# Sixteen items a chunk with their sums on ScalarE instead of twelve, in a bilinear interaction kernel

**Trace summary.** One profiled execution on the slowest core, in us unless ns is written; L12 is line 12 of the kernel. 1 busy time (PEld: TensorE's weight loads), 2 busy tenths in 40 slices (PEclk: granted clock), 3 DMA queues, 4 the chain that ended last, 5 costly groups with the idle time before them and its releaser, 6 DMA issues.

```text
span 773.8 us, 20751 instructions
## 1 busy us (share of the span) xinstructions
PE 720.1 (93%) x7600; PEld 474.2 (61%) x7600; DVE 650.5 (84%) x605; ACT 501.4 (65%) x3281; POOL 492.3 (64%) x518
## 2 busy tenths in 40 slices
PE   0268999999999999999999999999999999989997
PEld 0235666566666666666656666666666666656885
DVE  3657999799989998999899999999999999995311
ACT  3445776677747784867486758766777667684542
POOL 7777777777777777777777777777777774000000
PEclk9969999999999999999999999999999999999999
DMA  7731232222222223221422123122312221350100
GB/s 228 225 99 41 46 70 54 67 57 69 55 69 57 55 53 84 57 54 41 96 57 55 43 70 81 43 55 55 91 34 68 56 71 44 84 204 16 55 0 1
DMA packets 50333, 53.42 MB, mean 69 GB/s; under 512 B 16436, under 2 KB 37428, under 8 KB 50232
## 3 DMA queue, kind: packets, MB, share of 16 engines
q1 hardware_dynamic: 33848, 35.29, 15.8%
q0 software_dynamic: 16384, 16.81, 11.2%
HBM read 31.07 MB, written 4.33 MB: 46 GB/s over the span
## 4 chain that ended last, share of the span: by engine, by line
PE 74%; POOL 13%; issue 6%; DMA 3%; DVE 3%; ACT 1%; SPq 0%; DVEq 0%
PE t_ps L508 32%; PE z_ps L522 21%; POOL landing L455 8%; PE t_ps L498 8%; POOL nat L455 4%; PE x_ps L478 4%; PE t_ps L557 2%; DVE product L737 2%; PE t_ps L559 2%; PE t_ps L558 2%; DMA landing<-tbl,ids_sb 2%; DMA w_raw<-w 1%; PE t_ps L573 1%; PE t_ps L572 1%; PE t_ps L571 1%
## 5 line engine op out<-in xcount | busy, mean ns | idle before, releaser
L737 DVE TENSOR_TENSOR product<-t_ps,xt 128x1024 f32<-128x1024 f32 x368 | 432.6, 1215 | 36.7 <-PE t_ps L508 36.7
L455 POOL DMA_INDIRECT landing<-tbl,ids_sb x384 | 367.1, 956 | 117.0 <-issue 115.2
L619 ACT ACTIVATE product<-product 128x64 f32<-128x64 f32 x1536 | 368.2, 246 | 49.6 <-DVE product L737 45.1
L619 ACT ACTIVATION_READ_ACCUMULATOR product<-product 128x1 f32 x1536 | 293.8, 191 | 0.0
L508 PE MATMUL t_ps<-x_hi,k_hi 64*128 64x256 f32 x1600 | 247.9, 306 | 10.5 <-DVE x_lo L703 8.0
L508 PEld LDWEIGHTS t_ps<-x_hi,k_hi 64*128 64x128 f32 x1600 | 153.2, 188 | 158.2 <-DVE product L737 108.8
L508 PE MATMUL t_ps<-x_hi,k_lo 64*128 64x256 f32 x1600 | 227.6, 281 | 0.0
L508 PE MATMUL t_ps<-x_lo,k_hi 64*128 64x256 f32 x1600 | 227.4, 280 | 0.0
L522 PE MATMUL z_ps<-product,selector 128*32 128x512 f32 x1600 | 216.6, 614 | 0.5 <-DVE product L737 0.5
L508 PEld LDWEIGHTS t_ps<-x_hi,k_lo 64*128 64x128 f32 x1600 | 154.5, 189 | 2.4
L508 PEld LDWEIGHTS t_ps<-x_lo,k_hi 64*128 64x128 f32 x1600 | 154.0, 188 | 0.0
(11 more groups left out here) (45 smaller groups left out, 416.8 us busy)
## 6 DMA issues: line engine op xcount, KB each, us to landing
xe<-xt SPq DMA_DIRECT2D x128, 64.0 KB
xe<-xt SPq DMA_DIRECT2D x64, 128.0 KB
k_raw<-kern SPq DMA_DIRECT2D x15, 512.0 KB, 4.5
landing<-tbl,ids_sb POOLq DMA_INDIRECT x384
z_scratch<-z_stage SPq DMA_DIRECT2D x16, 256.0 KB
z_raw<-z_scratch SPq DMA_DIRECT2D x4, 1024.0 KB, 11.0
nat<-tbl,ids_sb POOLq DMA_INDIRECT x128, 2.5
z_scratch<-dense_t SPq DMA_DIRECT2D x64, 2.0 KB
```

The source lines that it names most:

```text
L455: pool.indirect_dma_start(out=to[:, t, a, :], out_offset=None, in_=tables[f][:, :], in_offset=bass.IndirectOffsetOnAxis(ap=ids_sb[:, c * T ...
L619: last = act.activation(place, place, ACT.Copy, accum_out=z_nat[:, t, block % 2, row:row + 1])
L737: dve.tensor_tensor(out, t, x, op=ALU.mult).then_inc(products_done, 1)
```

**Old kernel.**

| of the profile before | value |
|---|---|
| profiled execution, its own time | 775.47 us |
| its span | 773.8 us |
| TensorE busy (matmul) | 720.1 us |
| VectorE busy | 650.5 us |
| ScalarE busy | 501.4 us |
| GpSimd busy | 492.3 us |
| transposed sums added to the bank (L532), first and last of 8 chunks | 134.0 and 701.2 us |
| TensorE's waits for gathers of the first two fours, and of later fours | 28.5 and 7.8 us |

**Task.**

```python
e = jnp.stack([tbl_0[ids[:, 0]], ..., tbl_31[ids[:, 31]]], axis=1)      # 2048 x 32 x 64
z = jnp.einsum('bni,oni,bno->bn', e[:, row], kernel, e[:, col])         # 2048 x 496
h = jnp.concatenate([z, dense_ctx], axis=1)
h = jnp.maximum(h @ W_top1 + b_top1, 0.0)
h = jnp.maximum(h @ W_top2 + b_top2, 0.0)
y = h @ W_top3
```

**Patch.** Four things change. Sixteen items of a chunk are turned, two each for eight rows of the pair table, and 46 stay (23 units); there are still 62 items. The fours after the third are transposed 1 to 8 items later (FOUR_AT). ScalarE's sums of a chunk, 128 columns for each half of the batch chunk, are no longer added into the bank of sums: two transposes turn them into rows of their own, which ScalarE copies out and which are stored separately. In the first chunk VectorE's splits of eight of the sixteen parts of the matrices, and of the fours, read one of their two operands from PSUM; for the matrices ScalarE first copies the rounded part into a PSUM slot, and the first item waits for these eight splits. The dense inputs are stored once, at the start, with one DMA for each 512 rows.

```diff
-NAT_AT = {2: (4, 8), 3: (12, 17), 4: (21, 26), 5: (31, 36), 6: (41, 45), 7: (50, 54)}
+NAT_AT = {4: (4, 8), 6: (11, 15), 8: (19, 23), 10: (27, 31), 12: (35, 38), 13: (42, 45), 14: (47, 50), 15: (53, 56)}
...
-FOUR_AT = (-10, -7, -4, 0, 6, 12, 22, 32)
+FOUR_AT = (-10, -7, -4, 1, 9, 17, 27, 40)
...
-K_BEHIND_FOUR = (10, 12, 14, 16)
+K_BEHIND_FOUR = (8, 11, 14, 16)
+
+K_BY_PSUM = 8
...
+def nat_rows_at(g):
+
+    return [c for c in range(CHUNKS) if g == (c * N_ITEMS + 61 if c == CHUNKS - 1 else (c + 1) * N_ITEMS + 13)]
...
             def transpose_four(c, q, turns):
...
+                if 0 < n <= FOURS:
+
+                    pe.wait_ge(lo_made, n)
+                if turns:
+                    pe.wait_ge(nat_copied, turns)
...
             def contract(g):
...
+                if g == 0:
+
+                    pe.wait_ge(k_split_done, K_BY_PSUM)
...
             def sum_unit(u):
...
-                if u % UNITS == UNITS - 1:
-                    add_nat(u // UNITS)
...
-            def add_nat(c):
-
+            def turn_nat(c, fours):
                 pe.wait_ge(nat_summed, (c + 1) * len(NAT))
-                for half in range(2):
-                    for t in range(TILES):
-                        last = pe.matmul(z_ps[:, half * CHUNK + t * P:half * CHUNK + (t + 1) * P], z_nat[:, t, half, :],
-                                         identity[:], start=False, stop=False, skip_group_check=True)
-                last.then_inc(nat_added, 1)
+                pe.wait_ge(hi_made, fours)
+                for t in range(TILES):
+                    last = pe.transpose(x_ps[:NAT_ROWS, 0, t * P:(t + 1) * P], z_nat[:, c % 2, t, :], identity[:])
+                last.then_inc(nat_turned, 1)
...
             def round_k(n):
                 act.wait_ge(k_loaded[n], 16)
-                act.activation(k_part(k_hi, n), k_part(k_raw, n), ACT.Copy)\
-                   .then_inc(k_rounded, 1)
+                act.activation(k_part(k_hi, n), k_part(k_raw, n), ACT.Copy).then_inc(k_rounded, 1)
+                if n < K_BY_PSUM:
+                    act.wait_ge(k_rounded, n + 1)
+                    if n >= T_SLOTS:
+                        act.wait_ge(k_split_done, n - T_SLOTS + 1)
+                    act.activation(k_in_psum(n), k_part(k_hi, n).bitcast(F32), ACT.Copy).then_inc(k_shown, 1)
...
+            def take_nat(c):
+                act.wait_ge(nat_turned, c + 1)
+                if c:
+                    act.wait_ge(nat_stored, 16 * c)
+                act.activation(nat_stage[:NAT_ROWS, :], x_ps[:NAT_ROWS, 0, :], ACT.Copy).then_inc(nat_copied, 1)
...
             def split_k(n):
-                dve.wait_ge(k_rounded, n + 1)
-                dve.tensor_tensor(k_part(k_lo, n), k_part(k_raw, n), k_part(k_hi, n).bitcast(F32), op=ALU.subtract)\
-                   .then_inc(k_split_done, 1)
+                if n < K_BY_PSUM:
+                    dve.wait_ge(k_shown, n + 1)
+                    hi = k_in_psum(n)
+                else:
+                    dve.wait_ge(k_rounded, n + 1)
+                    hi = k_part(k_hi, n).bitcast(F32)
+                dve.tensor_tensor(k_part(k_lo, n), k_part(k_raw, n), hi, op=ALU.subtract).then_inc(k_split_done, 1)
 
             def split_four(c, q):
                 n = c * FOURS + q
                 dve.wait_ge(hi_made, n + 1)
-                dve.tensor_tensor(x_lo[:, n % X_SLOTS], xt[:, 2 * q:2 * q + 2, :], x_hi[:, n % X_SLOTS].bitcast(F32),
+
+                x = x_ps[:] if c == 0 else xt[:, 2 * q:2 * q + 2, :]
+                dve.tensor_tensor(x_lo[:, n % X_SLOTS], x, x_hi[:, n % X_SLOTS].bitcast(F32),
                                   op=ALU.subtract).then_inc(lo_made, 1)
```

More of the change, by code:

```diff
@@ L43 @@
     a, b, p = 2 * q, 2 * q + 1, q // 2
[L44 to L48, removed]
+    first = [NAT_TWOS if m in NAT_AT else 0 for m in (a, b)]
+    at = max(first)
+    rows = [(("row", m, k), ("row", m, k + 1)) for m, k0 in zip((a, b), first) for k in range(k0, at, 2)]
+    rows += [(("row", a, k), ("row", b, k)) for k in range(at, a)]
     inner = [(("x1", p, None), ("x2", p, None))] if q % 2 else []
@@ L53 @@
 ITEMS = [item for _, item in standard]
[L54 to L58, removed]
+for place, m, t in sorted((place, m, t) for m, places in NAT_AT.items() for t, place in enumerate(places)):
+    ITEMS.insert(place, ("nat", m, t))
+FIRST_ITEM = [min([ITEMS.index(item) for r, item in standard if r >= q] + [place for m in NAT_AT if m // 2 >= q for place in NAT_AT[m]])
               for q in range(FOURS)]
@@ L113, in inner_item, with z_row, nat_row @@
     return ITEMS.index((("x1", p, None), ("x2", p, None)))
[L116 to L121, removed]
-Z_ROWS = 2 * BLOCKS
[L126 to L135, removed]
+Z_ROWS = 2 * BLOCKS
+LAST_ROWS = 2 * (UNITS - (BLOCKS - 1) * UNITS_PER_BLOCK)
+LAST_AT = (Z_ROWS - 2) * P
+NAT_ROW_AT = LAST_AT + 8 * LAST_ROWS
+NAT_ROWS = len(NAT) * NAT_FIELDS
+DENSE_AT = NAT_ROW_AT + NAT_ROWS
+assert DENSE_AT + DENSE == Z_ROWS * P and NAT_ROWS <= P
+def z_row(j, half, group, h):
+    unit, item = divmod(STANDARD.index(j), 2)
+    quarter, r = 2 * item + group, 2 * (unit % UNITS_PER_BLOCK) + h
+    if unit // UNITS_PER_BLOCK == BLOCKS - 1:
+        return LAST_AT + (2 * quarter + half) * LAST_ROWS + r
+    return (2 * (unit // UNITS_PER_BLOCK) + half) * P + 32 * quarter + r
+def nat_row(m, group, e):
+    return (2 * list(NAT_AT).index(m) + group) * NAT_FIELDS + e
 K_PARTS = -(-NS // 8)
@@ L224, in last_unit, with stores_of_block @@
     return c * UNITS + min((b + 1) * UNITS_PER_BLOCK, UNITS) - 1
+def nat_rows_at(g):
+    return [c for c in range(CHUNKS) if g == (c * N_ITEMS + 61 if c == CHUNKS - 1 else (c + 1) * N_ITEMS + 13)]
+def stores_of_block(n):
+    c, b = divmod(n, BLOCKS)
+    return (c * (BLOCKS + 3) + b + 1) + 3 * (b == BLOCKS - 1)
 def lands(n):
@@ L271, in build @@
         nat = sb("nat", [P, 2, TILES, NAT_FIELDS, D], F32, pair_phase)
-        z_nat = sb("z_nat", [P, TILES, 2, P], F32, pair_phase)
+        z_nat = sb("z_nat", [P, 2, TILES, NAT_ROWS], F32, pair_phase)
+        nat_stage = sb("nat_stage", [P, CHUNK], F32, pair_phase)
         product = sb("product", [P, PRODUCT_SLOTS, 4, CHUNK], F32, pair_phase)
@@ L314, in build @@
         nat_summed = sem("nat_summed")
-        nat_added = sem("nat_added")
+        nat_turned = sem("nat_turned")
+        nat_copied = sem("nat_copied")
+        nat_stored = sem("nat_stored")
         z_copied = sem("z_copied")
@@ L320, in build @@
         k_rounded = sem("k_rounded")
+        k_shown = sem("k_shown")
         k_split_done = sem("k_split_done")
@@ L348, in k_part, with k_in_psum @@
             return tensors[8 * n // K_STEPS][:, first:first + min(8, NS - 8 * n), :]
+        def k_in_psum(n):
+            return t_ps[:, n % T_SLOTS].rearrange("p a s n -> p (a s n)").rearrange("p (s n) -> p s n", s=8)
         def z_bank():
@@ L364, in load_k, with z_to, store_nat, store_dense @@
                              kern[n, :, :min(8, NS - 8 * n), :]).then_inc(k_loaded[n], 16)
+            def z_to(c, row, rows):
+                w, part = divmod(c, 2)
+                return z_dram[w].rearrange("b p n -> (b p) n")[row:row + rows, part * CHUNK:(part + 1) * CHUNK]
             def finish_block(c, b):
-                w, part = divmod(c, 2)
                 n = c * BLOCKS + b
                 sp.wait_ge(z_copied, n + 1)
[L370 to L376, removed]
+                if b < BLOCKS - 1:
+                    sp.dma_start(z_to(c, 2 * b * P, 2 * P).rearrange("(s p) n -> p s n", s=2), z_stage[:]).then_inc(z_stored, 16)
+                else:
+                    for i in range(4):
+                        sp.dma_start(z_to(c, LAST_AT + 2 * i * LAST_ROWS, 2 * LAST_ROWS).rearrange("(s r) n -> r s n", s=2),
+                                     z_stage[32 * i:32 * i + LAST_ROWS]).then_inc(z_stored, 16)
+            def store_nat(c):
+                sp.wait_ge(nat_copied, c + 1)
+                sp.dma_start(z_to(c, NAT_ROW_AT, NAT_ROWS), nat_stage[:NAT_ROWS]).then_inc(nat_stored, 16)
+            def store_dense():
+                for w in range(WIDES):
+                    sp.dma_start(z_dram[w].rearrange("b p n -> (b p) n")[DENSE_AT:], dense_t[:, w * WIDE:(w + 1) * WIDE])\
                       .then_inc(dense_stored, 16)
@@ L393, in load_z @@
             def load_z(w):
-                sp.wait_ge(dense_stored, 16 * DENSE * (w + 1))
+                sp.wait_ge(dense_stored, 16 * WIDES)
+                sp.wait_ge(nat_stored, 16 * 2 * (w + 1))
+                sp.wait_ge(z_stored, 16 * stores_of_block(2 * (w + 1) * BLOCKS - 1))
                 sp.dma_start(z_raw[:, w], z_dram[w].rearrange("b p n -> p b n")).then_inc(z_loaded[w], 16)
@@ L407, in _ @@
             sp.dma_start(w3_sb[:], w3.rearrange("(p m) -> p m", p=P)).then_inc(small_loaded, 16)
+            store_dense()
             for c in range(CHUNKS):
@@ L410, in _ @@
                     fill_xe(c, p)
-                    if p == 2 and c and c % 2 == 0:
```

(53 more changed lines are left out.)

**Effect.** New time over old: 1.003, so close to no change.

The changed kernel takes 780.31 us (median of 15 runs, 776.43 to 781.9) against 777.9 us before. The ratio is 1.003, with a 95% interval of 1.0017 to 1.0044: slower by 0.3%.

What follows compares the result with a forecast made beforehand. GpSimd's gathers were to bound the middle chunks at about 80.0 us. Gains of 6 us there, 4.5 in the first chunk and start, 2.5 in the last, less 3 of ScalarE stall, made 10 us: 768 us, range 760 to 777.

Steps and rivals of the forecast that it cites:

- The start and the first chunk: First chunk: about 2.5 us from units and transposes off TensorE, 2 us at the start from splits reading PSUM.
- TensorE's part of a chunk: Each chunk: two units of 0.99 us and about 0.7 us of turning saved, some 2.5 us, to 78.5 us.
- The six chunks behind the first: Chunks 1 to 6, counted from 0: fall from 81.0 to about 80.0 us each, 6 us in all.
- the one floor: Chunks 1 to 6, counted from 0: GpSimd's 64 gathers at 1.25 us need 80.0 us and get no faster.
- the stall on ScalarE's added work: Mainly from item 42 on: four more turned items add 15.3 us a chunk to ScalarE; 3 us of stall in all.
- the last chunk was to save on TensorE: Last chunk: about 2.5 us saved on TensorE, part of it lost again to ScalarE.
- The way named as the strongest to a slower kernel: Chunk ends: ScalarE's backlog delays fours' rounding, VectorE waits 2.5 us more a chunk, 785 us; chance of slower 0.10.

**Why the prediction was wrong.**

A chunk is an eighth of the batch and has 62 items. A turned item is one whose sums ScalarE makes; a four is four gathered fields that are transposed together, copied and rounded by ScalarE and then split by VectorE, which subtracts the rounded part.

The main cause of the outcome is ScalarE. A turned item takes 3.82 us of it, and in the last chunk six such items from item 42 on, five pieces of weights and layer inputs and a wait for the weights' transfer stand in one queue. The last chunk took 87.0 us instead of 83.7, and the stretch from the last multiplication to the end 77.9 us instead of 73.5: 7.7 us lost. With half of ScalarE's sums left out in the last chunk alone, the two took 84.9 and 72.5 us, 7.5 us less; with 12 turned items and all else of the change they took 85.4 and 72.5 us, and the kernel ran at 0.9919 of the time before, where the whole change ran at 1.003. A smaller part is not ScalarE's sums: in both of these runs the last chunk stayed 1.2 to 1.7 us above the 83.7, with VectorE waiting 3.3 and 3.0 us for the first piece of the weights instead of 1.3, and a granted clock of 0.50 behind that. What made this wait longer stays open.

The forecast was 10 us less. In the traces 2.8 us were won by the end of the first chunk (forecast 4.5), 2.1 us in the next six (forecast 6), and 7.7 us were lost from the start of the last chunk on (forecast 0.5).

Step by step:

- The start and the first chunk were to give 4.5 us, by units taken off TensorE and by splits that no longer lengthen gathers. The mechanism held: behind the very first, the next 20 gathers all last 0.94 to 0.95 us, and the seventeenth starts 3.6 us earlier. But only 2.8 us were left at the end of that chunk, and five more traces with the same first chunk have 1.0 to 2.7 us. With 12 turned items and the rest of the change they were 5.6 us; no run shows what the four more items cost there.
- TensorE's part of a chunk was to be 78.5 us. That was right as a floor: in a run with 7 of 8 gathers and with half of ScalarE's sums from item 42 on left out, the middle chunks took 78.6 us, with TensorE busy for 79.93 of 80 us.
- The six chunks behind the first were to fall from 81.0 to 80.0 us, which GpSimd's 64 gathers need. The 81.0 us was a mean over unlike chunks: 83.2, then 80.1, 80.1, 81.2, 80.1, 80.1, and 83.7. So five of them already ran at the gathers' pace, and they could win nothing. The 3.2 us that were won there were all in the second chunk. There TensorE had waited 1.5 us for a gather, and its granted clock was 0.57 from 150 to 154 us, which an estimate from these figures puts at another 1.7 us; after the change it waited for no gather in that chunk, and the clock was 1.00. Whether the later transposes did that or the earlier start of the chunk, no run separates. The five others got 1 us longer together.
- GpSimd's gathers were named as the one floor there. There were two at the same height. VectorE waited 2.2 us in a middle chunk for fours that ScalarE rounded late. With 7 of 8 gathers and all sums the chunks stayed at 79.9 to 80.0 us; with both relieved they fell to 78.6 us; with all gathers and the late sums halved the kernel took 786.63 us (ratio 1.0106), as the gathers then held it, at up to 82.9 us a chunk.
- The step that failed and turned the sign is the stall on ScalarE's added work: 3 us in all, against 2.5 us that the last chunk was to save on TensorE. The last chunk took 3.3 us more and the stretch behind it 4.4 us more, and nothing was saved. The mean load, 72 of 80 us, looked bearable, but the last 20 items of the last chunk hold six turned items of 3.82 us, five pieces of about 1 us and the wait for the weights. And a new wait was not counted: in the last chunk the turn stands at item 61, ahead of the last units, and needs ScalarE's last sum. TensorE stood there for 5.0 us and then ran at a granted clock of 0.50, so that two units took 3.57 us instead of twice 0.99. With that wait taken away, the stretch behind the last multiplication took 72.7 us instead of 77.9, at a clock of 1.00.
- The way named as the strongest to a slower kernel, fours that ScalarE rounds late at each chunk's end, was the right engine and the wrong place: in the middle chunks it cost hardly more than the gathers allowed, and the loss lay in the last.

**What to carry to other kernels.**

Work moved from the busiest engine to one at 70% has to be placed against that engine's densest stretch, not its mean, and above all against the last stage, where other work queues on it and nothing runs ahead to hide it. Before a saving is multiplied by a number of stages, take the length of each: those that already run at another engine's pace give nothing. And a wait that is harmless in the middle, such as for sums that are only stored, must not stand in TensorE's order ahead of the work that ends the kernel.

**What the runs showed of the hardware.**

GpSimd's gathers last 0.94 us, and in the kernel before up to 1.97 us where VectorE subtracts with both operands in SBUF. With one operand in PSUM they do not: of 20 gathers that overlapped only such splits in the changed kernel none lasted over 0.95 us, while 4 of 8 beside splits of the matrices with both operands in SBUF lasted over 1.05 us, up to 1.83. By the Trainium skill, SBUF — State Buffer, "Who interferes with whom", a VectorE instruction with at most one SBUF input, outside its 2-port modes, does not contend with GpSimd, and one with two contends where GpSimd reads SBUF; the trace agrees with both. The same section tells of a probe in which a tensor_tensor did not stall DMAs, and infers that it leaves free what the generation of descriptors needs; here the indirect gathers did lengthen beside it, and the measurement decides.

That lengthening depends on which of the two begins first. Over the eight traces 597 gathers overlap a split of a four with both operands in SBUF, from the second chunk on. Of the 319 that had begun before the split none lasted over 0.95 us; of the 208 that began 0.1 to 0.5 us after it 195 lasted over 1.05 us, up to 1.40; of the 13 in between 7 did, up to 1.46; of the 57 that began later still none did. So less work on ScalarE could make middle chunks longer, 82.8 us for 80.6: in the longer ones six or seven of eight splits began just ahead of a gather, in the shorter one two.

At the end of the last chunk TensorE had no work for 5.0 us, up to 700.7 us. Its granted clock was 0.50, the lower of its two levels, from 699 to 705 us, and 0.94 over the 7 us that followed. Where that wait was taken away, the clock behind the last multiplication was 1.00. Shorter waits went with the lower level too: 3.8 us of TensorE up to 680.2 us in the changed kernel, with 0.50 from 679 to 685 us; 1.9 us up to 208.5 us with 12 turned items, with 0.50 from 209 to 212 us; and 1.5 us up to 149.5 us in the kernel before, with 0.57 from 150 to 154 us.
